# A ring of 15 strips in place of 13, and the transposed features in a buffer of their own

## What was changed

The ring's own memory gets 15 strips, so that it holds seven units and the half strip. The memory comes from the area that is set aside for GpSimd's transfers (1024 bytes are asked for) and from buffers that now share space: `gram_all` and `f1` become parts of one buffer `shared`, and `f2` lies over the end of it in place of a piece of `early`. All four units in `early` are now loaded as soon as the pair tiles are done with; the unit that was put off behind the features (`units.pop(10)` to place 13) goes back to its place. `ones` and `k_all` move to other small buffers, and the memset of `ones` waits until the column sums have been used.

```diff
-    units.insert(13, units.pop(10))
...
-        Z_OWN = 13
+        Z_OWN = 15
...
-        f2 = early[0:FEATS, 0:n]
         own_twos = (Z_OWN - 1) // 2
...
-        reuse = after - 1
...
-        gram_all = sb("gram_all", [BLK, REGIONS, max(WIDE, 48)])
-        dia_sb = gram_all[:, :, :].rearrange("p m w -> p (m w)")[:, 0:quarter]
+        shared = sb("shared", [BLK, REGIONS * WIDE + nb * FEATS])
+        gram_all = shared[:, 0:REGIONS * WIDE].rearrange("p (m w) -> p m w", m=REGIONS)
+        f1 = shared[:, REGIONS * WIDE:].rearrange("p (b f) -> p b f", b=nb)
+        f2 = shared[0:FEATS, REGIONS * WIDE + nb * FEATS - n:]
+        dia_sb = shared[:, 0:quarter]
         gram = sb("gram", [BLK, WIDE])
-        f1 = sb("f1", [BLK, nb, FEATS])
...
-        k_all = gram_all[0:1, :, :].rearrange("p m w -> p (m w)")[:, 512:512 + BLK]
+        k_all = rs[0:1, :, :].rearrange("p r f -> p (r f)")[:, 0:BLK]
         k_col = sb("k_col", [BLK, 1])
-        ones = gram_all[0:1, :, :].rearrange("p m w -> p (m w)")[:, 0:512]
+        ones = col_sum[0:1, :, :].rearrange("p b c -> p (b c)")
...
-            for u in range(own_twos + 1, own_twos + 1 + reuse):
+            for u in range(own_twos + 1, own_twos + 1 + after):
                 load(u)
             sp.wait_ge(from_pe, 1)
             load(own_twos)
-            for u in range(own_twos + 1 + reuse, len(units)):
+            for u in range(own_twos + 1 + after, len(units)):
                 _, s, turn = home(u)
-                if turn == 0 and s >= own_twos + reuse:
-                    sp.wait_ge(col_term_done, banks)
-                    sp.wait_ge(row_term_done, 1)
-                    sp.wait_ge(dia_ready, 1)
-                if turn:
-                    sp.wait_ge(z_out[s], 16 * turn)
+                sp.wait_ge(z_out[s], 16 * turn)
                 load(u)
...
+            pool.wait_ge(to_pe, 1)
             nc.gpsimd.memset(ones, 1.0).then_inc(ones_done, 1)
...
-    nc = bacc.Bacc("TRN2", target_bir_lowering=False, num_devices=1)
+    nc = bacc.Bacc("TRN2", target_bir_lowering=False, num_devices=1, dynamic_dma_scratch_size=1024)
```

## What the kernel has to compute

```python
def _gn(v, G=8, eps=1e-5):            # over pairs of channels and all positions
    v = v.reshape(B_, G, C_ // G, H_, W_)
    return (v - v.mean((2, 3, 4))) / sqrt(v.var((2, 3, 4)) + eps)

for weights, bias in layers:          # four of them
    g = _gn(x)
    Y = 0
    for i, blocks in enumerate(PARTITIONS):      # 15 ways to tie in and out axes
        Y += einsum(..., g, weights[i]) / denom  # g, g^T, row / column sums, diagonal, ...
    x = x + Y + bias.sum()
```

## Where the time went without the edit

| | us |
|---|---|
| time, median of 3 runs | 1950.24 |
| lowest, highest | 1950.18, 1955.7 |
| profiled execution: span from first to last instruction | 1947.9 |
| TensorE matmul busy | 1573.7 (81%) |
| VectorE busy | 1297.6 (67%) |
| ScalarE, GpSimd busy | 81.8 (4%), 295.6 (15%) |
| share of transfers in the chain that ended last | 74% |

### Its profile

How to read it: one execution, slowest core, us unless ns; L and a number is a source line. 1 busy time by engine, 2 the same in 40 slices (tenths; PEclk the granted TensorE clock), 3 DMA queues, 4 the chain that set the end, 5 groups by cost and what they waited for, 6 DMA issues and landing times.

```text
span 1947.9 us, 42202 instructions
## 1 busy us (share of the span) xinstructions
PE 1573.7 (81%) x19274; PEld 965.8 (50%) x19278; DVE 1297.6 (67%) x1260; ACT 81.8 (4%) x85; POOL 295.6 (15%) x670
## 2 busy tenths in 40 slices
PE   6888888888888899997777777777787787777785
PEld 5877888887888853443333333333333333333332
DVE  5988889888988846775555555555555555555554
ACT  0111110011111110000000000000000000000000
POOL 7433444333333310000000000000000000000000
PEclk9999999999999998999999999999999999999998
DMA  9999999999999979999999999999999999999998
GB/s 379 415 413 415 425 428 429 429 427 429 429 427 430 427 316 384 429 429 430 432 431 431 430 431 431 430 430 432 431 430 431 431 432 431 430 431 431 431 430 370
DMA packets 58796, 821.81 MB, mean 422 GB/s; under 512 B 8376, under 2 KB 8504, under 8 KB 9080
## 3 DMA queue, kind: packets, MB, share of 16 engines
q1 hardware_dynamic: 39048, 551.77, 66.8%
q10 hardware_dynamic: 19696, 269.40, 32.4%
HBM read 551.75 MB, written 269.09 MB: 421 GB/s over the span
## 4 chain that ended last, share of the span: by engine, by line
DMA 74%; PE 15%; DVE 6%; issue 4%; SPq 0%; ACT 0%; DVEq 0%
DMA early<-strip_in 28%; DMA early<-pairs 25%; DMA out<-early 21%; PE ps L881 11%; DVE ring_own L618 3%; PE ps L758 2%; DVE early L728 1%; DVE early L736 1%; PE ps L783 0%; PE ps L889 0%; PE ps L888 0%; PE ps L862 0%; PE ps L809 0%; PE ps L769 0%; ACT early L583 0%
## 5 line engine op out<-in xcount | busy, mean ns | idle before, releaser
L881 PE MATMUL ps<-ring_own,mixer 128*128 128x512 f32 x1252 | 593.0, 631 | 140.7 <-DMA ring_own<-strip_in 114.1
L758 PE MATMUL ps<-early 128*64 128x66 f32 x16896 | 554.9, 225 | 123.8 <-DMA early<-pairs 112.0
L618 DVE TENSOR_REDUCE ring_own<-early 128x32 f32<-128x2048 f32 x264 | 590.6, 2281 | 79.6 <-DMA early<-pairs 79.5
L758 PEld LDWEIGHTS ps<-early 128*64 128x64 f32 x16896 | 537.4, 139 | 141.1 <-DMA early<-pairs 96.0
L728 DVE SCALAR_TENSOR_TENSOR ring_own<-ps,row_sum,stage 128x512 f32<-128x512 f32 (+3 forms) x233 | 301.6, 1295 | 322.0 <-PE ps L881 322.0
L881 PEld LDWEIGHTS ps<-ring_own,mixer 128*128 128x128 f32 x1252 | 246.8, 202 | 487.2 <-issue 471.9
L881 PE MATMUL ps<-early,mixer 128*128 128x512 f32 x800 | 376.5, 627 | 89.6 <-DMA early<-strip_in 81.6
L728 DVE SCALAR_TENSOR_TENSOR early<-ps,row_sum,stage 128x1024 f32<-128x1024 f32 (+2 forms) x152 | 192.5, 1267 | 199.1 <-PE ps L881 199.1
L881 PEld LDWEIGHTS ps<-early,mixer 128*128 128x128 f32 x800 | 157.0, 201 | 308.7 <-issue 294.9
L443 POOL TENSOR_TENSOR gram_all<-gram_all,stage 128x512 f32<-128x512 f32 x132 | 167.6, 1291 | 0.0
L736 DVE SCALAR_TENSOR_TENSOR ring_own<-ps,row_sum,stage 128x488 f32<-128x488 f32 (+43 forms) x308 | 133.4, 475 | 0.0
(11 more groups left out here) (137 smaller groups left out, 101.9 us busy)
## 6 DMA issues: line engine op xcount, KB each, us to landing
early<-pairs SPq DMA_DIRECT2D x132, 2080.0 KB, 15.3
ring_own<-strip_in SPq DMA_DIRECT2D x78, 2048.0 KB, 49.1
out<-ring_own ACTq DMA_DIRECT2D x78, 2048.0 KB, 38.5
early<-strip_in SPq DMA_DIRECT2D x50, 2048.0 KB, 49.0
out<-early ACTq DMA_DIRECT2D x50, 2048.0 KB, 38.5
const<-const_f SPq DMA_DIRECT2D x1, 773.5 KB, 23.7
ring_own<-dia_pair SPq DMA_DIRECT2D x1, 640.0 KB, 23.5
ring_own<-half_in SPq DMA_DIRECT2D x1, 512.0 KB, 34.5
```

Of the source, the lines that this page charges most:

```text
L618: nc.vector.tensor_reduce(part_sum[:, t % sums], pairs_of(s), AX.XYZ, ALU.add).then_inc(summed, 1)
L758: last = mm(regions(parity)[lane:lane + WIDE, m // BANK_REGIONS, m % BANK_REGIONS], chunk(slot, k, False), chunk(slot, k, True), start=ope ...
L881: last = mm(ps[:, first + at // BANK, 0:piece], mixer[:, :, :].rearrange("p a m -> p (a m)"), buf[:, at:at + piece], start=True, stop=True)
```

## On the chip

Faster: a run takes 0.6% less time than it did.

The changed kernel takes 1941.29 us (median of 5 runs, 1939.43 to 1942.67) against 1950.24 us before (5 runs, 1948.59 to 1955.7): a ratio of 0.994, 95% interval 0.9926 to 0.9955, which is 8.8 to 14.4 us less. The medians lie 8.95 us apart (0.9954, near the end of that interval), the spans of the two profiled executions 8.4 us (1939.5 against 1947.9 us).

What follows compares the result with a forecast made beforehand. Transfers bound the kernel where the change acts; two more units loaded into the stretch before the first store save 9.9 us, so 1950.24 - 9.9 gives 1940.3 us, between 1937 and 1945.5.

Steps and rivals of the forecast that it cites:

- The forecast of 9.9 us less: Before the first store: eleven units loaded instead of nine, two more units, 4.19 MB, 9.9 us at 424 GB/s.
- One unit, one half: Early loads: one more unit in the ring's own memory, one in pair-tile buffers no longer waiting for features, 4.9 us each.
- Bytes moved earlier are not moved later: From 750 us on everything waits for transfers again, so bytes loaded early are saved there; gain 9.9 us.
- The first mixing matmul: End of the serial chain over the features: chain keeps its length, so this matmul stays near 722 us.
- The feared slower end: Behind the last load: two more stores and one exposed 4.9 us transfer, giving 1955.1 us; chance of slower 0.03.

## Review

### Why the prediction was right

The prediction was 1940.3 us with a range of 1937 to 1945.5; the changed kernel takes 1941.29 us, against 1950.24 before. The forecast of 9.9 us less was worked out as two more units of 2.10 MB, at 424 GB/s, loaded into a stretch in which the transfers stood still.

**The main cause.** Between the last pair tile and the first store the kernel can only load, and only as far as its buffers reach; then the transfers stand still until the first mixed unit has been stored (7 GB/s from 720 to 730 us before the change, 310 GB/s after it). This stretch is called the hole here. The change loads eleven units of 2.10 MB before the first store (and the half strip) in place of nine. That this is the gain, and that the longer ring in the later stage has no share in it that can be seen, was shown from both sides. With everything changed but two of the early loads held back until the first store had landed, the kernel took 1951.01 us against 1951.0 us of the kernel before (ratio 0.9994, interval 0.9981 to 1.0006). With all eleven loaded early and one buffer then left unused, so that ten rotate as before, it took 1943.12 us against 1951.7 us (0.9947, interval 0.9931 to 0.9963; the change itself 0.994, interval 0.9926 to 0.9955). No run with eleven units loaded early took over 1944.44 us, and no run of the kernel before or with the two loads held back under 1948.33 us.

**One unit, one half.** The prediction counted one unit for the two more strips and one for the features that no longer lie in a pair-tile buffer, 4.9 us each. The features moved alone gave a ratio of 0.9972 (0.9958 to 0.9986), the strips alone 0.9974 (0.9962 to 0.9986): 0.28% and 0.26%, and 4.9 us are 0.25%. The bytes moved from 700 to 730 us rose by 1.96 MB with the features moved alone, by 1.59 MB with the strips alone and by 4.07 MB with both. The two profiled executions with one unit more lie only 1.6 and 2.1 us under the one before, and in them the first mixing matmul came 2.8 and 3.5 us later than before; so the halves rest on the times of 12 runs each.

**Bytes moved earlier are not moved later.** This held: from 800 to 1880 us the transfers run at 431 GB/s before and after, and in all four experiments.
**What the sum of 9.9 us left out.** The interval of the ratio, 8.8 to 14.4 us, holds 9.9 us, so the times do not show the sum to be wrong. But the two profiled executions lie 8.4 us apart, and the rows say how that comes about. Around the hole, from 700 to 760 us, the rate went from 301 to 365 GB/s: 3.84 MB more, 9.1 us at 424 GB/s (the kernel before, then the changed one; the last column is GB/s):

```profile
700.00:760.00 60.00, 59.25 (x195) 24.05 (x196) 31.03 (x75) 3.00 (x7) 0.00 (x0) 0.96 0.73 301
700.00:760.00 60.00, 59.36 (x192) 24.03 (x190) 31.03 (x75) 3.00 (x7) 0.00 (x0) 0.96 0.87 365
```

The first mixing matmul, forecast to stay near 722 us, came at 723.17 in place of 722.21 us, and the first store was issued as much later, at 732.71 in place of 731.75 us. TensorE's granted clock from 700 to 710 us was 0.85 in this execution and 1.00 before. From 700 to 703 us it was 0.50, the lower of its two levels (1.2 GHz), and 1.00, the upper (2.4 GHz), in the kernel before, though TensorE's matmuls ahead of it were the same, with gaps of up to 1 us, in both. Nine warm-up matmuls of the serial chain took 3.56 us there, against 1.97 us later in the same chain (the changed kernel's chain: start us, us, what):

```profile
699.98 3.56 PE ps L778 x9
...
707.05 1.97 PE ps L778 x9
```

Then, from 760 to 800 us, the changed kernel moves less than the kernel before, 403 against 429 GB/s: 1.04 MB or 2.5 us given back. The end gave a little: against 431 GB/s the last stretch from 1880 us lacked 3.01 MB before (67.9 us, with 26.25 MB moved) and lacks 2.40 MB now (59.5 us, 23.24 MB), 1.4 us less. Together 9.1 - 2.5 + 1.4 = 8.0 us, near the 8.4 us between the two executions. The sum of 9.9 us had neither the 2.5 us nor the 1.4 us, nor the later first matmul; that the 1.4 us make up for over half of the 2.5 us is luck.

For the loss between 760 and 800 us the rows suggest a cause, which was not isolated. The chain shows TensorE on the half strip's diagonal from 752.35 to 762.02 us, and ScalarE issues no store of a full unit between the fourth, at about 753 us, and 774.72 us. Every buffer is full by then, so a load can only follow a store's landing: SyncE issues one at 767.68 us and the next at 782.86 us, 15 us later. The rate falls behind that gap, to 397, 338 and 354 GB/s in the three stretches of 5 us from 780 to 795 us. The gap alone does not do it: before the change SyncE issues no load between 767.94 and 787.78 us, 20 us, and the rate holds. There the unit put off behind the features is loaded at 762.24 us, one load more just ahead of the gap. The other two kernels that had all their buffers loaded before the first store show the same dip (407 GB/s with one buffer left unused later, 404 GB/s with the features moved alone). The two others that still had a buffer to load for the first time after the first store do not (430 GB/s with the strips alone, 432 GB/s with two loads held back).

The issues of loads around that gap, first of the kernel before, then of the changed one (start us, us, engine, operation):

```profile
762.24 0.33 SPq L373 DMA_DIRECT2D early<-strip_in  x1
767.94 0.33 SPq L373 DMA_DIRECT2D ring_own<-strip_in  x1
787.78 0.33 SPq L373 DMA_DIRECT2D ring_own<-strip_in  x1
```

```profile
757.22 0.33 SPq L372 DMA_DIRECT2D ring_own<-strip_in  x1
767.68 0.33 SPq L372 DMA_DIRECT2D ring_own<-strip_in  x1
782.86 0.33 SPq L372 DMA_DIRECT2D ring_own<-strip_in  x1
789.67 0.33 SPq L372 DMA_DIRECT2D ring_own<-strip_in  x1
```

**The feared slower end.** The prediction named one way to a slower kernel, 1955.1 us: with the longer ring, loads would run ahead of stores and leave two more stores and one exposed transfer behind the last load. The first half happened: the last unit's mixing starts at 1893.80 us in place of 1923.05 us, 46 us before the end, with stores alone behind it. The second half did not cost anything, because those stores run at the full rate: 428 and 436 GB/s from 1910 to 1930 us, after the last matmul. Nor is it the longer ring that lets the loads run ahead: with the strips alone the last unit's mixing started at 1915.27 us, with the features moved alone, on the ring of before, at 1906.16 us. The last stretches of the changed kernel:

```profile
1900.00:1910.00 10.00, 2.60 (x7) 0.81 (x5) 4.66 (x8) 0.00 (x0) 0.00 (x0) 0.90 1.01 434
1910.00:1920.00 10.00, 0.00 (x0) 0.00 (x0) 0.00 (x0) 0.00 (x0) 0.00 (x0) 0.50 1.00 428
1920.00:1930.00 10.00, 0.00 (x0) 0.00 (x0) 0.00 (x0) 0.00 (x0) 0.00 (x0) 0.50 1.02 436
1930.00:1935.00 5.00, 0.00 (x0) 0.00 (x0) 0.00 (x0) 0.00 (x0) 0.00 (x0) 0.50 0.69 295
```

TensorE is idle from 1910 us on, and the transfers fall off only after 1930 us.

### What to carry to other kernels

In a kernel that the transfers bound, look for the stretches in which they stand still, and ask what limits how far the loads run ahead there; each buffer more is worth its bytes over the rate, as long as the stretch lasts. In the stage where the transfers are always busy a longer ring gained nothing that could be seen here (1951.01 against 1951.0 us with two loads held back): it only lengthened the queues. When such a hole is filled, look at the first stretch behind it, where every buffer is full and each load has to wait for a store; here it ran at 403 GB/s over 40 us, in place of 429 GB/s before.

### What the runs showed that was not expected

How the time under way is split between loads and stores hardly changes through the long stage once it is reached, and the rate, 431 GB/s in all six kernels, does not depend on it. From 1000 to 1200 us the median times to landing in the kernel before, with ten units in rotation, were 48.8 us for a load and 38.5 us for a store; in the changed kernel, with eleven, 15.6 and 81.3 us:

```profile
out<-ring_own ACTq DMA_DIRECT2D x13, 2048.0 KB, 38.5
ring_own<-strip_in SPq DMA_DIRECT2D x12, 2048.0 KB, 48.8
```

```profile
out<-ring_own ACTq DMA_DIRECT2D x12, 2048.0 KB, 81.3
ring_own<-strip_in SPq DMA_DIRECT2D x12, 2048.0 KB, 15.6
```

The first fence is the kernel before, the second the changed one. From 1700 to 1800 us the times were still 49.1 and 38.0 us, and 17.1 and 80.2 us. The sums of a load's and a store's time from 1000 to 1200 us are 87.3 and 96.9 us, and they follow the number of units in rotation alone. With ten in rotation after eleven early loads it is 19.8 + 67.6 = 87.4 us, with the features alone moved 16.9 + 70.4 = 87.3 us; with eleven it is 48.7 + 48.4 = 97.1 us for the strips alone and 20.2 + 77.0 = 97.2 us with two loads held back. One unit more in rotation adds 9.6 to 9.9 us, the time in which 4.19 MB pass at 431 GB/s (9.7 us), so a long time to landing here is the depth of the queue and says nothing of the rate. The split does not follow the ring: a load takes 48.7 to 48.8 us in the two kernels in which one unit waits for the features, and 15.6 to 20.2 us in the four others. Why that is so was not shown.

The two queues each have half of the transfers' time in that stretch (50.2% and 50.4% in the kernel before). The Trainium skill's page "DMA: Bandwidth & Descriptors", section "Queues, rings and completion order", says that each transfer engine takes turns between the queues that have work for it, packet by packet. No run here tests that: a ring stores as many bytes as it loads, so the shares would be equal by any other rule too.

TensorE's granted clock in the serial chain differs from one profile to the next: from 700 to 710 us it was 1.00 in the kernel before and with two loads held back, and 0.85, 0.83, 0.81 and 0.69 in the other four kernels, of which one (0.69) had the features where they were before. Such a figure is a mean over time at the one and at the other of the two levels, 2.4 and 1.2 GHz. The first mixing matmul came between 722.21 us, in the kernel before, and 725.67 us, in the kernel with 0.69. The clock of these 10 us is not all of it: with two loads held back it was 1.00, and the first matmul came at 723.84 us. One profile of each kernel does not tell whether the change has a share in this.
